# One tensor_tensor in place of several tensor_scalars for the one-hots of a two-network graph kernel

## The chip, the cores and the metric

The kernel runs on one NeuronCore of a Trainium2 chip (trn2). The metric is the device time of one execution in microseconds, lower is better. Before the change it was run three times: 6554.31, 6565.94 and 6573.42 us, median 6565.94.

## What is computed

There are 12,500 nodes with 128 features and 200,000 edges, each with a source, a target, a type from 0 to 8 and 16 attributes. Two networks follow each other, each with a residual and a layer norm:

```python
x = layernorm(x + gated(x, src, dst, type))      # one round of messages and a GRU cell
x = layernorm(x + gin(x, src, dst, attr))        # three layers
# gated: messages = segment_sum(h[src] @ W_msg.T + b_msg + embed[type], dst); GRU(messages, h)
# gin, layer 0: agg = segment_sum(h[dst] + ee, src); layers 1, 2: segment_sum(concat(h[dst], ee), src)
#   ee = attr @ enc_w + enc_b, with a self loop per node; then w1, batch norm, relu, w2, (relu)
```

Every sum over edges is a product with a one-hot matrix on TensorE: for a tile of 128 edges (one per partition), row e of the one-hot has a 1 in the column of e's node within its block of 128 nodes.

## The kernel before

The nodes are 98 blocks of 128, the edges 1563 tiles of 128. Five engine queues run programs that are written out by hand and wait for each other by semaphores. There is no planner: the order of each queue is the order of its program. The kernel has three stages.

**Sort and cells** (up to about 2105 us). The edges, sorted by target, are sorted by source. The tiles come in 25 windows; each window has up to 20 *rank groups* of GT = 4 tiles, 443 in all. For a rank group, DVE writes the one-hots of the 4 x 98 block numbers (`rank_onehot`, L1841, three buffers `OH`), TensorE counts with triangular matrices (`ranks_tensor`, L2452), DVE multiplies with the one-hots (L1890) and reduces (L1901). At the end of a window `window_places` (L1808, last instruction L1839) gives each edge its place, and POOL scatters the records of the window, one indirect DMA per tile (L2758). From the fourth window on DVE, TensorE and ACT also build, beside the ranks, the *cells*: matrices of edge counts between 512 sources and 128 targets. DVE makes the one-hots (L1865, L1871), TensorE multiplies them (L2479), ACT copies the product (L2271), the SP queue transposes it by DMA (L2856) and stores it.

**First sums** (about 2109 to 3083 us). The messages are summed in *slots*, each of four tiles (395 slots). For each slot DVE writes four one-hots of 256 columns and a small one-hot of the types (`first_onehots`, L2020). The first 52 blocks are *counted*: their sums came from the cells, only the types are summed here. For the others POOL gathers the rows of x, one indirect DMA per tile (L2773, 739 of them) into a ring of 16 slots, and TensorE sums them (L2590). DVE's program (L2041) writes the one-hots of slot k + 2 ahead of the node steps of slot k; every fourth slot brings a node block to its end, and its steps (sum, gates, row, norm) are spread over the slots behind it. With those steps come DVE operations on the GRU and the norm, some of which read PSUM.

**Layers** (about 3083 us to the end). Three layers of 25 groups of four blocks. TensorE multiplies the stored counts with the node rows (L2708, 52 columns of blocks in three bf16 parts). The edges that did not fit in the counts are gathered: POOL fetches their rows (L2791), three tiles to a *row group*, 882 row groups in all, into ten buffers `GL`. DVE writes the three one-hots of a row group (`rows_onehot`, L2057) into ten buffers `SL`, three row groups in a run for each block, and TensorE sums (L2678). A row group's buffers come free with its sums (`row_sum`), for POOL and DVE alike. In the first layer DVE also makes the one-hots of the attributes (L2076) and splits attributes into parts (L2083, L2087).

IOTM is an f16 tile of 7 x 14 block numbers at a pitch of 16; IO256 and IOTH are f16 tiles of 256 and 128 column numbers. KEY, DREL and RELA hold one f32 number for each edge. All lie in SBUF.

Of the kernel before, what the change touches and what calls it, by code (L numbers as in the profile page):

```python
# [12 lines left out]
P = 128  # L13
N = 12500
NB = 98
# [9 lines left out]
GT = 4  # L25
# [11 lines left out]
LT = 3  # L37
LR = 10
# [279 lines left out]
def tiles_of(q, tiles):  # L318
    return min(GT, tiles - GT * q)
# [33 lines left out]
def group_of(r):  # L353

    return next(x for x in GRP if x.group0 <= r < x.group0 + x.groups)
# [1082 lines left out]
def program(nc, x, dst, src, typ, ea, wmsgT, wihT, whhT, emb, bmsg, bih, bhh, encT, w1a, w1b, w2, pv, out):  # L1438
    ctx = ExitStack()
    with ctx:  # L1440
        def sb(name, shape, dt=F32, into=ctx):
            return into.enter_context(nc.sbuf_tensor(name, shape, dt))
# [3 lines left out]
        def sem(name):  # L1446
            made_sems.append(Sem(ctx.enter_context(nc.semaphore(name))))
            return made_sems[-1]
# [39 lines left out]
        IOTH = sb("IOTH", [P, P], F16)  # L1488
# [5 lines left out]
        RELA = sb("RELA", [P, NS], F32, quick)  # L1494
# [9 lines left out]
        DREL = sb("DREL", [P, C], F32, front)  # L1504
# [8 lines left out]
        IO256 = sb("IO256", [P, 256], F16, front)  # L1513
# [13 lines left out]
        IOTM = sb("IOTM", [P, 7, NB // 7 + 2], F16, front)  # L1527
# [32 lines left out]
        KEY = [big(80) for _ in range(2)]  # L1560
# [3 lines left out]
        OH = [big(GT * NB // 2).bitcast(F16).rearrange("p (c b) -> p c b", b=NB) for _ in range(3)]  # L1564
# [26 lines left out]
        SL = sb("SL", [P, LR, LT, P], BF16, layers)  # L1591
# [31 lines left out]
        hot = sem("rank_onehots")  # L1623
# [19 lines left out]
        q0_hot = sem("q0_onehots")  # L1643
# [35 lines left out]
        row_hot = sem("row_onehots")  # L1679
# [161 lines left out]
        def rank_onehot(v, w, i):  # L1841
            g = w.g0 + i
            if g >= 3:
                v.wait_ge(rank.sem, g - 2)
            for c in range(GT):
                at = GT * i + c
                got = v.tensor_scalar(OH[g % 3][:, c, :], IOTM[:, :, 0:NB // 7], KEY[w.q % 2][:, at:at + 1], None, ALU.is_equal)  # L1847
            got.then_inc(*hot.inc())

        def cells_vector(v, m):  # L1850
            x = UNITS[m]
# [22 lines left out]
        def sort_vector(v):  # L1874
            window_keys(v, WIN[0])
            rank_onehot(v, WIN[0], 0)
            rank_onehot(v, WIN[0], 1)
            for w in WIN:
                for i in range(w.groups):
                    g = w.g0 + i  # L1880
                    if i == 2 and w.q < 24:
                        window_keys(v, WIN[w.q + 1])
                    if g - 1 in XAT:
                        x_rest(v, XAT[g - 1])
                    if g - 2 in XAT:
                        x_low(v, XAT[g - 2])
                    v.wait_ge(rank.sem, g + 1)
                    if CARRY[g][0]:
                        v.tensor_copy(CAR[:, g % 2, :], PS[g % 2][:, (GT - 1) * NB:GT * NB]).then_inc(*car.inc())  # L1889
                    v.tensor_tensor(PRD[g % 2], PS[g % 2][:, 0:GT * NB].rearrange("p (c b) -> p c b", b=NB),  # L1890
                                    OH[g % 3][:, :, :], ALU.mult).then_inc(*prod.inc())
                    if i + 2 < w.groups:
                        rank_onehot(v, w, i + 2)
                    elif w.q < 24:
                        rank_onehot(v, WIN[w.q + 1], i + 2 - w.groups)
                    if w.q == 0 and 1 <= i < 7:
                        keys_vector(v, i - 1)
                    for m in UNIT_AT[g]:
                        cells_vector(v, m)
                    v.wait_ge(prod.sem, g + 1)  # L1900
                    v.tensor_reduce(RNK[w.q % 2][:, GT * i:GT * i + GT], PRD[g % 2], X, ALU.add).then_inc(*dve.inc())  # L1901
                    for x in PIECES:
                        if x.w is w and x.b == GT * (i + 1):
                            window_places(v, x)
                if w.q == 1:
                    order_vector(v)
# [113 lines left out]
        def first_onehots(v, q, hot, types):  # L2020

            n = tiles_of(q, C)
            for i in range(n):
                got = v.tensor_scalar(hot[:, i, :], IO256[:, :], DREL[:, GT * q + i:GT * q + i + 1], None, ALU.is_equal)  # L2024
            got.then_inc(*q0_hot.inc())
            v.tensor_tensor(types[:, 0:n, :], IO256[:, 0:9].unsqueeze(1).broadcast_to([P, n, 9]),
                            TYPF[:, GT * q:GT * q + n].unsqueeze(2).broadcast_to([P, n, 9]), ALU.is_equal).then_inc(*q0_hot.inc())

        def slot_onehots(v, k):
            q, dense, _ = SLOTS[k]  # L2030
            if dense:
                if q >= DR:
                    v.wait_ge(q0_sum.sem, COUNTED[q - DR] + 1)
                first_onehots(v, q, SXD[:, q % DR, :, :], OTD[:, q % DR, :, 0:9])
            elif dense is not None:
                r = q - QS0
                if r >= QR:
                    v.wait_ge(q0_sum.sem, GATHERED[q - QR] + 1)
                first_onehots(v, q, SX[:, r % QR, :, :], XG[:, r % QR, :, 3 * P:3 * P + 9])
# [17 lines left out]
        def rows_onehot(v, r):  # L2057

            x = group_of(r)
            g = r - x.group0  # L2060
            q = SQ * x.u + g
            if r >= LR:
                v.wait_ge(row_sum.sem, r - LR + 1)
            for i in range(LT):
                got = v.tensor_scalar(SL[:, r % LR, i, :], IOTH[:, :], RELA[:, LT * q + i:LT * q + i + 1], None, ALU.is_equal)  # L2065
            got.then_inc(*row_hot.inc())

        def cells_onehot(v, n):

# [34 lines left out]
        def layer_vector(v, k):  # L2104
# [97 lines left out]
            for c in range(x.nb):  # L2202
                if x.lay == 0 and x.block0 + c + 1 < NB:
                    cells_onehot(v, x.block0 + c + 1)
                if c == 0 and attrs:
                    attrs_rest(v, k + 1)
                while hot_so_far[0] < min(x.group0 + KQ * c + LEAD, x.group0 + x.groups if c == 0 else 3 * NB * KQ):
                    rows_onehot(v, hot_so_far[0])
                    hot_so_far[0] += 1
                if c == 0 and attrs:  # L2210
                    attrs_low(v, k + 1)
                if c == 1 and k:
                    rest()
                    if before < SG:
                        attr_rest()
                if c == 2 and k:
                    low()
                    if before < SG:
                        attr_low()
                rows_reduced(v, x, c)  # L2220
# [965 lines left out]
```

## Time and profile before

| | |
|---|---|
| median of three runs | 6565.94 us |
| the profiled execution | 6568.23 us |
| its span, first to last instruction | 6566.4 us |
| mean granted TensorE clock | 0.94 of full speed |
| PE busy | 5720.3 us (87%) |
| DVE busy | 3483.4 us (53%), 14291 instructions |
| ACT busy | 1430.1 us (22%) |
| POOL busy | 4778.4 us (73%), 4959 instructions |

The profile is of one execution on the chip. PE is TensorE's matmuls, DVE VectorE, ACT ScalarE, POOL GpSimd, SP the queue that issues most DMAs. L1847 is line 1847 of the kernel. "Busy" of a group of instructions counts time once where two of them overlap, "mean" is that of one instruction alone. The table of stretches gives the busy time and the number of instructions of each engine between two times; the waits name who ended an engine's idle time. "Issue" there is idle time for which the profile shows no wait. POOL's indirect DMAs are instructions of POOL: it makes the descriptors itself.

### The profile page before, as it was taken

To read this page: it belongs to the slowest core of one execution; us is meant where nothing else is said; L and a number is where in the kernel's file an instruction comes from. 1 tells how busy PE (TensorE), PEld (TensorE's weight loads), DVE (VectorE), ACT (ScalarE), POOL (GpSimd) and SP (SyncE) were. 2 spreads that over 40 slices of the span, in tenths; PEclk is the share of its full clock that TensorE was granted. 3 is DMA by queue.
4 is the path that set the end of the run, shared out by engine and by line. 5 is a ranking of instruction groups with operands and counts; after the bars stand their busy time and mean duration, and the time that the engine had idled before them with its cause. 6 is when DMAs were issued, how large, how long until landed. Compare 5 with 4: busy or idle time off the path is not lost.

```text
span 6566.4 us, 88590 instructions
## 1 busy us (share of the span) xinstructions
PE 5720.3 (87%) x28673; PEld 2819.7 (43%) x28807; DVE 3483.4 (53%) x14291; ACT 1430.1 (22%) x2862; POOL 4778.4 (73%) x4959
## 2 busy tenths in 40 slices
PE   4588888787875777875999999999999999999999
PEld 1243433333332444443444544444454444445444
DVE  8698888878775666665444445422222222222222
ACT  2134334343432222222222222200000000000000
POOL 6777777677777777775777777777777777777775
PEclk9999999999997777777999999999999999999999
DMA  7499999999997444445888888888888889888886
GB/s 267 97 244 248 246 245 249 249 246 246 247 246 180 122 120 121 117 122 150 242 256 256 240 255 251 257 263 256 250 252 251 258 250 274 245 250 246 255 246 191
DMA packets 1390703, 1478.15 MB, mean 225 GB/s; under 512 B 818695, under 2 KB 1131926, under 8 KB 1390246
## 3 DMA queue, kind: packets, MB, share of 16 engines
q1 hardware_dynamic: 1177750, 1123.36, 62.1%
q0 software_dynamic: 212496, 349.08, 20.8%
q8 instruction: 241, 3.95, 0.3%
q14 instruction: 216, 1.77, 0.1%
HBM read 1024.47 MB, written 280.48 MB: 199 GB/s over the span
## 4 chain that ended last, share of the span: by engine, by line
PE 56%; POOL 4%; DMA 3%; issue 2%; DVE 2%; ACT 1%; SPq 0%; DVEq 0%; ACTq 0%
PE ps L2708 36%; PE ps L2678 7%; POOL BIG L2773 4%; PE ps L2590 2%; PE ps L2641 2%; PE ps L2551 2%; PE ps L2552 1%; PE ps L2652 1%; PE ps L2653 1%; DMA RECL<-rec_q 1%; PE ps L2553 1%; DMA HP<-h_dense 1%; DVE BIG L2024 1%; DMA MS<-counts 0%; PE ps L2657 0%
## 5 line engine op out<-in xcount | busy, mean ns | idle before, releaser
L2791 POOL DMA_INDIRECT GL<-h_gathered,IDXA x2646 | 2564.7, 969 | 909.1 <-issue 764.7
L2708 PE MATMUL ps<-MS,HP 128*128 128x512 bf16 (+1 forms) x11700 | 2707.3, 376 | 33.1 <-DMA MS<-counts 21.0
L2758 POOL DMA_INDIRECT rec_q<-BIG x1563 | 1502.7, 961 | 598.5 <-issue 460.7
L2708 PEld LDWEIGHTS ps<-MS,HP 128*128 128x128 bf16 x11700 | 1132.5, 98 | 1257.2 <-issue 109.1
L2493 PE MATMUL ps<-MT,XPS 128*128 128x512 bf16 x3781 | 1098.2, 401 | 117.1 <-DMA XPS<-x_parts 33.1
L2271 ACT CAST MT<-ps 128x512 bf16<-128x512 f32 x1274 | 667.8, 597 | 1169.4 <-DMA BIG<-MT 958.3
L2773 POOL DMA_INDIRECT BIG<-x_parts,SRCq x739 | 706.1, 955 | 227.0 <-issue 220.3
L2479 PE MATMUL ps<-BIG 128*128 128x512 bf16 x1181 | 473.2, 401 | 286.5 <-ACT MT L2271 138.4
L2099 DVE TENSOR_REDUCE ROW<-ps 128x128 f32<-128x384 f32 x294 | 162.1, 552 | 961.2 <-PE ps L2678 961.2
L2678 PE MATMUL ps<-GL,SL 128*128 128x384 bf16 (+1 forms) x2646 | 594.3, 334 | 26.0 <-issue 26.0
L2493 PEld LDWEIGHTS ps<-MT,XPS 128*128 128x128 bf16 x3822 | 387.1, 102 | 507.5 <-issue 107.4
L1871 DVE TENSOR_SCALAR BIG<-I,BIG 128x516 bf16<-128x516 f16 x1274 | 524.2, 473 | 9.3 <-PE ps L2479 9.3
L2065 DVE TENSOR_SCALAR SL<-IOTH,RELA 128x128 bf16<-128x128 f16 x2646 | 472.4, 282 | 0.0
L2414 ACT ACTIVATE HID<-ps,SCL 128x512 f32<-128x512 f32 (+1 forms) x150 | 112.5, 766 | 1531.3 <-PE ps L2644 1510.7
L2678 PEld LDWEIGHTS ps<-GL,SL 128*128 128x128 bf16 x2646 | 259.1, 98 | 294.4 <-issue 27.4
L2590 PE MATMUL ps<-BIG 128*128 128x393 bf16 x1459 | 299.4, 361 | 78.9 <-DMA BIG<-x_parts,SRCq 78.8
L2479 PEld LDWEIGHTS ps<-BIG 128*128 128x128 bf16 x1274 | 129.6, 102 | 525.9 <-DVE BIG L1865 221.9
L2024 DVE TENSOR_SCALAR BIG<-IO,DREL 128x256 bf16<-128x256 f16 x1579 | 354.0, 302 | 0.1
L1847 DVE TENSOR_SCALAR BIG<-IOTM,BIG 128x98 f16<-128x98 f16 x1772 | 340.4, 254 | 0.0
L1865 DVE TENSOR_SCALAR BIG<-I,BIG 128x132 bf16<-128x132 f16 x1274 | 268.2, 273 | 0.5
L1889 DVE CAST CAR<-ps 128x98 f16<-128x98 f32 x429 | 108.9, 254 | 291.4 <-PE ps L2466 283.8
L1890 DVE TENSOR_TENSOR BIG<-ps,BIG 128x392 f32<-128x392 f32 x443 | 246.8, 557 | 15.1 <-PE ps L2466 15.1
(225 smaller groups left out, 4787.1 us busy)
## 6 DMA issues: line engine op xcount, KB each, us to landing
MS<-counts SPq DMA_DIRECT2D x936, 512.0 KB
counts<-BIG SPq DMA_DIRECT2D x312, 512.0 KB, 3.9
XPS<-x_parts SPq DMA_DIRECT2D x168, 384.0 KB, 5.1
GL<-h_gathered,IDXA POOLq DMA_INDIRECT x2646
rec_q<-BIG POOLq DMA_INDIRECT x1563
rec_q<-BIG SPq DMA_DIRECT2D x44, 490.0 KB, 10.5
HTI<-h_cols SPq DMA_DIRECT2D x72, 256.0 KB, 6.5
RECL<-rec_q SPq DMA_DIRECT2D x24, 520.0 KB, 6.5
```

Source lines behind the costliest of these rows:

```text
L1871: v.tensor_scalar(OHD[c % 8], I516[:, :, 0:172], DSF[k % 2][:, par, x.at + i:x.at + i + 1], None, ALU.is_equal).then_inc(*ohd.inc())
L2024: got = v.tensor_scalar(hot[:, i, :], IO256[:, :], DREL[:, GT * q + i:GT * q + i + 1], None, ALU.is_equal)
L2065: got = v.tensor_scalar(SL[:, r % LR, i, :], IOTH[:, :], RELA[:, LT * q + i:LT * q + i + 1], None, ALU.is_equal)
L2271: s.copy(MT[:, m % 3, 512 * i:512 * (i + 1)], PS[2 + c % 4][:, :]).then_inc(*mt_out.inc())
L2479: t.matmul(PS[2 + c % 4][:, :], OHS[m % 3][:, i, 0:P], OHD[c % 8][:, 0:512], start=True, stop=True).then_inc(*mt.inc())
L2493: got = t.matmul(PS[6 + x.j % 2][:, :], XPS[:, x.load % 3, i, part, :], MT[:, m % 3, 512 * i:512 * (i + 1)], start=4 * x.u + i + part == 0 ...
L2590: got = t.matmul(PS[b % 3][:, 0:393], SX[:, r, i, P * half:P * (half + 1)], XG[:, r, i, 0:393], start=q == 4 * b - 2 and i == 0, stop=q == ...
L2678: got = t.matmul(bank[:, 0:w], SL[:, r % LR, i, :], GL[:, r % LR, i, 0:w], start=at + i == 0, stop=at == KQ - 1 and i == LT - 1, skip_grou ...
L2708: got = t.matmul(bank[:, 0:w].rearrange("p (b c) -> p b c", c=P), HP[:, d, part, :], MS[:, i % MR, 0:x.nb, d % MB, :], start=d + part == 0 ...
L2758: g.indirect_dma_start(out=RAd, out_offset=bass.IndirectOffsetOnAxis(ap=POSI[:, c:c + 1], axis=0), in_=RECA[q % 3][:, c - a, :], in_offset ...
L2773: g.indirect_dma_start(out=XG[:, r % QR, i, 0:3 * P], out_offset=None, in_=XPd, in_offset=bass.IndirectOffsetOnAxis(ap=SRCi[:, GT * q + i: ...
L2791: g.indirect_dma_start(out=GL[:, r % LR, i, 0:3 * P], out_offset=None, in_=HGd[lay], in_offset=bass.IndirectOffsetOnAxis(ap=IDXA[:, a + i: ...
```

## The change

Three helpers wrote their one-hots tile by tile with `tensor_scalar`: an f16 row of numbers against one f32 number per partition. Each of them now makes one `tensor_tensor` with both inputs broadcast: the row of numbers is repeated for each tile, and the f32 number of each edge is repeated along its row. The output, its buffers and the semaphores stay the same: the last instruction of a group raised the semaphore before, the only one does now.

```diff
@@ rank_onehot
-            for c in range(GT):
-                at = GT * i + c
-                got = v.tensor_scalar(OH[g % 3][:, c, :], IOTM[:, :, 0:NB // 7], KEY[w.q % 2][:, at:at + 1], None, ALU.is_equal)
-            got.then_inc(*hot.inc())
+            key = KEY[w.q % 2][:, GT * i:GT * i + GT]
+            v.tensor_tensor(OH[g % 3][:, :, :].rearrange("p c (a b) -> p c a b", a=7),
+                            key.unsqueeze(2).unsqueeze(3).broadcast_to([P, GT, 7, NB // 7]),
+                            IOTM[:, :, 0:NB // 7].unsqueeze(1).broadcast_to([P, GT, 7, NB // 7]), ALU.is_equal).then_inc(*hot.inc())
@@ first_onehots
-            for i in range(n):
-                got = v.tensor_scalar(hot[:, i, :], IO256[:, :], DREL[:, GT * q + i:GT * q + i + 1], None, ALU.is_equal)
-            got.then_inc(*q0_hot.inc())
+            v.tensor_tensor(hot[:, 0:n, :], IO256[:, :].unsqueeze(1).broadcast_to([P, n, 256]),
+                            DREL[:, GT * q:GT * q + n].unsqueeze(2).broadcast_to([P, n, 256]), ALU.is_equal).then_inc(*q0_hot.inc())
@@ rows_onehot
-            for i in range(LT):
-                got = v.tensor_scalar(SL[:, r % LR, i, :], IOTH[:, :], RELA[:, LT * q + i:LT * q + i + 1], None, ALU.is_equal)
-            got.then_inc(*row_hot.inc())
+            v.tensor_tensor(SL[:, r % LR, :, :], RELA[:, LT * q:LT * q + LT].unsqueeze(2).broadcast_to([P, LT, P]),
+                            IOTH[:, :].unsqueeze(1).broadcast_to([P, LT, P]), ALU.is_equal).then_inc(*row_hot.inc())
```

The one-hots of the cells (L1865, L1871) and of the attributes (L2076) stay tensor_scalars.

## Rows read from the trace of the kernel before

**Rows 1.** POOL's indirect DMAs by line: durations in ns, smallest, median, largest.
```profile
L2758 POOL DMA_INDIRECT rec_q<-BIG x1563: 952/958/1733, 22.9 to 2105.7; - x196
...
L2773 POOL DMA_INDIRECT BIG<-x_parts,SRCq x739: 942/946/1414, 2108.9 to 3038.8; - x185
...
L2791 POOL DMA_INDIRECT GL<-h_gathered,IDXA x2646: 940/946/2482, 3083.5 to 6512.7; - x189
```

**Rows 2.** Waits of POOL, first sums: us in total, times, longest.
```profile
POOL BIG L2773 <- issue: 220.3, 717, 2.2
```

**Rows 3.** Table of stretches: sort twice, first sums, layers 1 and 2; busy us (instructions).
```profile
core 0: us, PE busy (x) PEld busy (x) DVE busy (x) ACT busy (x) POOL busy (x), PEclk, DMA share, GB/s
...
400.00:1100.00 700.00, 570.78 (x2735) 275.11 (x2788) 604.38 (x2224) 274.92 (x531) 503.04 (x526) 0.95 1.09 247
1200.00:1900.00 700.00, 556.01 (x2613) 264.63 (x2663) 557.32 (x2058) 272.69 (x531) 496.60 (x519) 0.94 1.09 246
2108.90:3040.00 931.10, 730.64 (x4128) 415.82 (x4128) 620.35 (x3070) 242.83 (x612) 706.08 (x739) 0.76 0.44 121
3083.00:4276.00 1193.00, 1145.77 (x6482) 567.60 (x6483) 574.28 (x2479) 277.44 (x554) 889.88 (x882) 0.98 0.85 253
4276.00:5396.00 1120.00, 1114.86 (x5332) 538.81 (x5331) 274.14 (x1124) 88.03 (x132) 838.85 (x882) 1.00 0.86 254
```

**Rows 4.** Waits of POOL, layer 1 and layer 2.
```profile
POOL GL L2791 <- PE ps L2678: 53.4, 67, 7.0
...
POOL GL L2791 <- PE ps L2678: 25.6, 43, 7.0
```

**Rows 5.** Waits of all engines, 400 to 1900 us.
```profile
ACT MT L2271 <- DMA BIG<-MT: 861.8, 260, 8.0
...
POOL rec_q L2758 <- DVE BIG L1839: 87.5, 17, 9.6
```

**Rows 6.** Groups of DVE instructions by shape: busy us, mean ns, idle before.
```profile
L2065 DVE TENSOR_SCALAR SL<-IOTH,RELA 128x128 bf16<-128x128 f16 x2646 | 472.4, 282 | 0.0
L2024 DVE TENSOR_SCALAR BIG<-IO,DREL 128x256 bf16<-128x256 f16 x1579 | 354.0, 302 | 0.1
L1847 DVE TENSOR_SCALAR BIG<-IOTM,BIG 128x98 f16<-128x98 f16 x1772 | 340.4, 254 | 0.0
...
L2083 DVE TENSOR_TENSOR ER<-RECL,EAP 128x1496 f32<-128x1496 f32 x25 | 42.9, 1717 | 85.8 <-ACT EAP L2401 85.7
...
L2018 DVE TENSOR_TENSOR PC<-RT,PC 128x512 bf16<-128x512 f32 x24 | 16.5, 686 | 28.7 <-ACT PC L2357 28.7
...
L2014 DVE TENSOR_TENSOR RT<-Y,PC 128x512 f32<-128x512 f32 x24 | 16.4, 682 | 3.1 <-ACT PC L2349 3.1
```

**Rows 7.** Timeline of DVE, two adjoining slots: start us, us, instructions.
```profile
2405.00 0.88 DVE L2024 TENSOR_SCALAR BIG<-IO,DREL 128x256 bf16<-128x256 f16 x4
2405.80 0.19 DVE L2026 TENSOR_TENSOR BIG<-IO,TYPF 128x36 bf16<-128x36 f16 x1
2405.91 0.96 DVE L2024 TENSOR_SCALAR BIG<-IO,DREL 128x256 bf16<-128x256 f16 x4
```

**Rows 8.** Timelines of DVE and POOL at 3271 us.
```profile
3271.32 1.72 DVE L2083 TENSOR_TENSOR ER<-RECL,EAP 128x1496 f32<-128x1496 f32 x1 [0.64 <-ACT EAP L2401]
...
3271.38 2.48 POOL L2791 DMA_INDIRECT GL<-h_gathered,IDXA  x1 [0.30 <-issue]
```

**Rows 9.** Timelines of DVE and POOL at 3198 us.
```profile
3198.48 0.68 DVE L2151 TENSOR_TENSOR PCL<-RL,PCL 128x512 bf16<-128x512 f32 x1
3199.08 0.67 DVE L2134 TENSOR_TENSOR TP<-TR,TP 17x512 bf16<-17x512 f32 x1
...
3198.89 1.69 POOL L2791 DMA_INDIRECT GL<-h_gathered,IDXA  x1 [0.30 <-issue]
```

**Rows 10.** Timelines of DVE and POOL at 131 us.
```profile
131.59 1.78 DVE L1782 TENSOR_TENSOR DREL<-DSTq,BIG 128x1563 f32<-128x1563 int32 x1
133.29 0.68 DVE L1794 TENSOR_TENSOR PC<-RT,PC 128x512 bf16<-128x512 f32 x1
...
132.80 1.40 POOL L2758 DMA_INDIRECT rec_q<-BIG  x1 [0.30 <-issue]
```

## The prediction

> **What bounds the kernel now.** I read the table of stretches first, then the waits of the POOL queue, then single instructions of POOL and DVE side by side.
>
> POOL issues one indirect DMA per tile of 128 edges. An undisturbed one takes 0.946 us in the later stages and 0.958 us in the sort [rows 1], and 0.307 us of issue lies between two (220.3 us over 717 [rows 2]): a period P of 1.25 us, 1.26 in the sort.
>
> - *First sums, 2108.9 to 3040.* 739 gathers in 931.1 us are 1.26 us each [rows 3]. POOL issues one behind the other; its only sizeable entry among the waits is issue [rows 2]. PE has 200 us of idle time there and DVE 311 [rows 3]. What POOL loses here, the kernel loses.
> - *Layers.* 882 gathers at 1.251 us are 1103 us; layer 1 takes 1193 us, layer 2 1120 [rows 3], and layer 3 repeats layer 2 (1117). PE is busy nearly all the time and sets the pace. POOL's waits for row sums (53.4 us 67 times, 25.6 us 43 times [rows 4]) include the usual 0.307 each, so its real slack is 33 us in the first layer and 12 in each later one, beside the lead that ten buffers give (eight full ones of three gathers, 8 x 3.75 = 30 us). Layer 1 also has long DVE operations that cost POOL time already (its sum is 1.009 us of busy time a gather against 0.951 in layer 2 [rows 3]).
> - *Sort and cells.* From 400 to 1100 and from 1200 to 1900 DVE's load falls from 604 to 557 us, because later windows have fewer rank groups, yet ACT does the same 531 copies and POOL 526 and 519 scatters [rows 3]. DVE's time is not the pace. ACT waits 861.8 us for transposes to free a cell buffer, and POOL waits 87.5 us over 17 windows (5.1 us a window) for places [rows 5].
>
> **The instructions.** The three new operations have a 4-byte operand and run at one element per cycle in any row that I can find: 1496 elements take 1717 ns, 512 take about 684 [rows 6], 1.05 ns an element. That gives 558 ns for 392 elements (rank), 1221 for 1024 (first sums), 550 for 384 (rows). One DVE instruction starts about 0.08 us before the end of the one ahead [rows 7], so DVE is held 0.48, 1.14 and 0.47 us. Before it was 340.4/443 = 0.77 us, 354.0/395 = 0.90 and 472.4/882 = 0.54 [rows 6]. DVE therefore gains 443 x 0.29 = 128 us in the sort at most, loses 395 x 0.24 = 95 us in the first sums, and gains 882 x 0.07 = 62 us in the layers. All three are covered: the sort by the transposes, the layers by PE, the first sums by POOL (95 us against 311 us of idle time). Were the first cover gone, the sort could give back POOL's waits for places, up to 88 us; without the last, the first sums would lose up to 95. PE's work, the semaphores and the DMA lists do not change; each group still raises its semaphore once, at the end of its last tile.
>
> **What the change does to POOL.** DVE's operation at 3271.32 has two inputs in SBUF and ends at 3273.04. POOL's gather that starts at 3271.38, inside it, lasts 2.48 instead of 0.95 us and ends 0.82 us behind DVE's end [rows 8]. So a gather needs something 0.946 - 0.82 = 0.126 us after its start at the latest, which an operation with two SBUF inputs holds until it ends. The old tensor_scalars do this hardly at all: the median of the 739 gathers among 1579 of them is still 946 ns [rows 1]. The new operations all have two SBUF inputs.
>
> The Trainium skill, "SBUF — State Buffer", section "Who interferes with whom", says that a DVE instruction with two SBUF inputs contends with GpSimd instructions that read SBUF, and that tensor_tensor was not seen to stall DMA since descriptors go through the write interface. By its last half the sum would be zero here (a rival below); the trace has the 2.48 us gather against it.
>
> An operation of duration d is exposed for h = d - 0.126: 1.095 us (first sums), 0.432 (rank), 0.424 (rows). At a random phase it costs POOL h*h/2P if h < P, and h - P/2 if h is longer.
>
> What is open is whether POOL gets in between two such operations that follow each other. The rows disagree. At 3198.89 a gather that began under L2151 waited until the end of L2134 behind it (3199.08 + 0.67 + 0.82 = 3200.57, as seen [rows 9]): kept out. At 132.80 a scatter that began under L1782 ended 0.83 us behind it, though L1794 had started at 133.29 [rows 10]: let in. So each term has two ends.
>
> 1. *First sums, let in.* 395 x 1.095^2 / 2.5 = 189 us. POOL's period grows with it; per gather d x (1.251 + d) = 395/739 x 0.5995, d = 0.218, 161 us in all, 0.41 an operation. Of a node's four slots two come directly behind each other (2405.00, 2405.91 [rows 7]); the gather released by the first reaches the port again 1.25 us later, some 0.1 us before the second ends. So (3 x 0.41 + 0.1)/4 x 395 = 131 us.
> 2. *First sums, kept out.* The 36-element operation behind each slot [rows 7] prolongs it to h = 1.2, and the two adjoining slots make one of 2.4. A node has 7.54 gathers (9.43 us): d x (9.43 + d) = 7.54 x (1.2^2 + 1.2^2 + 2.4^2)/2, d = 2.7, times 98 nodes 265 us.
> 3. *Layers, let in.* 882 x 0.424^2 / 2.5 = 63 us, 21 a layer: 33 us of slack cover layer 1; layers 2 and 3 exceed theirs by 9 each, which the lead of 30 covers. Zero.
> 4. *Layers, kept out.* DVE makes three row groups in a run: h = 0.47 + 0.47 + 0.55 - 0.126 = 1.36, cost 1.36 - 0.63 = 0.73, times 294 runs 215 us, 72 a layer: 39 over in layer 1, 60 in each later one, less the lead of 30: 129 us.
> 5. *Sort.* 443 x 0.432^2 / 2.52 = 33 us, 1.5 us a window against 5.1 us of waiting; a rank operation stands alone between operations that have at most one input in SBUF. Zero; some 4 us at most before the first cells, where the saved DVE time stands against it.
> 6. *Behind the last gather* some eight slots lie on the path: 8 x 0.24 = 2 us.
>
> I take the middle between let in and kept out, since one row speaks for each: 198 us in the first sums. In the layers the run of three then costs (0.21 + 0.73)/2 = 0.47, 46 us a layer: 13 over in layer 1, 34 and 34 in the others, less 30: about 50. Sum on the profiled execution (6568.2 us, span 6566.4): 6568 + 198 + 50 + 2 = 6818. The median of the three runs is 2 us lower: 6816, say 6815.
>
> **Rivals.**
> - *POOL is always let in.* 6566 + 131 + 2 = about 6700. For it: the port is free for a moment between two operations, and no gather of the first sums, where four tensor_scalars follow each other, lasted over 1.41 us [rows 1]. Against it: rows 9.
> - *POOL is always kept out.* 6566 + 265 + 129 + 2 = about 6960. Against it: rows 10.
> - *The operations do not hold POOL up,* because their second input is one element repeated, or the wait of rows 8 belongs to large f32 tiles. Then only the covered DVE terms are left: 6566, within 10 us. Against it: the contention appears for 512 as for 1496 elements, and the maximum among the gathers of the first sums is 1414 ns [rows 1], 0.47 above the median, with operations of 684 ns [rows 6].
> - *Faster: DVE does pace the sort.* 3 x 443 fewer instructions there, and POOL's waits for places shrink. It decides if cells come late because DVE is late; price up to 88 us, with no holding up elsewhere: 6480. Against it: the pace does not follow DVE's load [rows 3].
>
> The Trainium skill, "VectorE: DVE Perf Modes", section "Rules for kernel authors", advises fewer operations rather than fewer semaphores. That is this last rival's rule; here it holds for DVE's own time in two of three places.
>
> **How the numbers follow.** Middle 0.40, always let in 0.26, always kept out 0.22, no holding up 0.06, faster 0.06. A change under 0.3% (20 us) cannot be told from none here. Slower 0.88, same 0.06, faster 0.06. The range leaves out the last two cases (0.12) and some 0.08 at the outer sides of always let in and always kept out: 6660 to 6985; the middle's own is 6740 to 6880.
>
> **What would show it.** Right: DVE operations near 0.56, 1.22 and 0.55 us, the same for every instance; mean gather in the first sums 1.2 us instead of 0.955, with POOL's gaps still 0.31; that stage some 200 us longer, the sort's end where it was; in layers 2 and 3 PE waiting for gathers now and then. Wrong: gathers at 0.95 us beside the new operations (then no loss), a sort that ends over 20 us earlier (DVE was the pace), or PE's idle time unchanged in the layers (POOL is let in).

## The result and the profile after

The kernel after takes 6743.55 us (median of 8 runs, 6738.89 to 6755.77), the one before 6565.63 us in the same comparison: ratio 1.0271, 95% interval 1.026 to 1.0282, so 2.7% slower. The forecast was 6815 us with a range of 6660 to 6985: the direction and the cause (POOL waiting for operations with two SBUF inputs) came out; the size was 71 us too large, since the sum took a mean of two cases that occur at different places. The profiled execution took 6736.69 us, span 6734.9 (before 6568.23 and 6566.4).

The page of the kernel after, groups of instructions (count, busy us, mean ns, idle before). L2756, L2771 and L2789 are the three indirect DMAs of POOL, L2023 and L2063 the new operations of the first sums and of the layers:

```profile
L2789 POOL DMA_INDIRECT GL<-h_gathered,IDXA x2646 | 2681.8, 1014 | 856.2 <-issue 776.8
...
L2756 POOL DMA_INDIRECT rec_q<-BIG x1563 | 1530.7, 979 | 567.8 <-issue 456.1
...
L2771 POOL DMA_INDIRECT BIG<-x_parts,SRCq x739 | 837.0, 1133 | 227.1 <-issue 222.8
...
L2023 DVE TENSOR_TENSOR BIG<-IO,DREL 128x1024 bf16<-128x1024 f16 x395 | 478.7, 1212 | 0.0
...
L2063 DVE TENSOR_TENSOR SL<-RELA,IOTH 128x384 bf16<-128x384 f32 x882 | 438.0, 551 | 0.0
```

Durations after, by line (ns, smallest, median, largest), against [rows 1]:

```profile
L2756 POOL DMA_INDIRECT rec_q<-BIG x1563: 952/958/2088, 21.9 to 2103.1; - x196
...
L2771 POOL DMA_INDIRECT BIG<-x_parts,SRCq x739: 942/946/1936, 2106.3 to 3166.7; - x185
...
L2789 POOL DMA_INDIRECT GL<-h_gathered,IDXA x2646: 940/946/3828, 3212.5 to 6705.2; - x189
...
L1846 DVE TENSOR_TENSOR BIG<-BIG,IOTM x443: 550/557/628, 8.1 to 2036.2; 128x392 f16<-128x392 f32 x148
```

The medians of POOL have not moved; its tails have. An undisturbed gather costs the same, but many now stand behind something. POOL's busy time grows by 276 us (4778.4 to 5054.4), DVE's by 12. The table of stretches after (us; busy us and count of PE, PEld, DVE, ACT, POOL; granted clock, DMA share, GB/s), rows as in [rows 3] and layer 3 as the last:

```profile
400.00:1100.00 700.00, 557.48 (x2740) 271.47 (x2794) 571.05 (x1740) 274.48 (x532) 511.63 (x528) 0.97 1.09 248
1200.00:1900.00 700.00, 551.70 (x2629) 264.77 (x2682) 536.35 (x1679) 275.09 (x535) 508.82 (x523) 0.95 1.09 247
2106.30:3168.00 1061.70, 777.84 (x4128) 431.09 (x4128) 750.24 (x1905) 242.69 (x612) 836.84 (x739) 0.73 0.38 106
3212.50:4465.20 1252.70, 1180.08 (x6651) 582.44 (x6652) 576.14 (x1938) 280.92 (x560) 977.86 (x882) 0.97 0.82 245
4465.20:5587.50 1122.30, 1112.26 (x5276) 537.16 (x5275) 257.93 (x500) 87.03 (x129) 853.64 (x883) 1.00 0.86 253
5587.50:6706.00 1118.50, 1109.66 (x5277) 535.98 (x5275) 296.88 (x768) 63.84 (x101) 850.13 (x882) 1.00 0.84 251
```

Where the 168.5 us of span went, by the times at which POOL's lines begin and end in [rows 1] and here (layer 2 begins with the 883rd gather of the layers' line, at 4276.2 us before and 4465.2 after):

| stretch | before | after | difference |
|---|---|---|---|
| start to the first gather | 2108.9 | 2106.3 | -2.6 |
| first gather to the first of the layers | 974.6 | 1106.2 | +131.6 |
| layer 1 | 1192.7 | 1252.7 | +60.0 |
| layers 2 and 3 | 2237.5 | 2240.9 | +3.4 |
| behind the last gather | 52.7 | 28.8 | -23.9 |

The first sums and layer 1 lose. The last row shows part of it given back: the work left behind the last gather takes 24 us less, which fits a lead of POOL over TensorE that is used up.

How a gather is held up and released shows in the timelines of DVE and POOL of the kernel after. First sums:

```profile
2128.76 1.19 DVE L2023 TENSOR_TENSOR BIG<-IO,DREL 128x1024 bf16<-128x1024 f16 x1
2129.87 0.19 DVE L2025 TENSOR_TENSOR BIG<-IO,TYPF 128x36 bf16<-128x36 f16 x1
2129.98 1.22 DVE L2023 TENSOR_TENSOR BIG<-IO,DREL 128x1024 bf16<-128x1024 f16 x1
...
2129.51 1.26 POOL L2771 DMA_INDIRECT BIG<-x_parts,SRCq  x1 [0.30 <-issue]
2131.08 0.95 POOL L2771 DMA_INDIRECT BIG<-x_parts,SRCq  x1 [0.30 <-issue]
```

The first L2023 ends at 2129.95; the gather that began under it ends 0.82 us later, at 2130.77, although two more operations with two SBUF inputs had started meanwhile: let in. The next gather is 0.126 us old at about 2131.2, when the second L2023 ends, and takes 0.95. Layer 1:

```profile
3323.91 2.30 DVE L2074 TENSOR_SCALAR OHL<-IOTH,RECL 128x128 bf16<-128x128 f16 x13
3326.02 1.49 DVE L2063 TENSOR_TENSOR SL<-RELA,IOTH 128x384 bf16<-128x384 f32 x3
3327.43 0.68 DVE L2149 TENSOR_TENSOR PCL<-RL,PCL 128x512 bf16<-128x512 f32 x1
3328.03 0.67 DVE L2132 TENSOR_TENSOR TP<-TR,TP 17x512 bf16<-17x512 f32 x1
...
3326.46 3.07 POOL L2789 DMA_INDIRECT GL<-h_gathered,IDXA  x1 [0.30 <-issue]
```

This gather ends at 3329.53, 0.83 us behind the end of L2132, the fifth operation: kept out to the end of the run, 2.12 us lost. And layer 2, with the same five operations:

```profile
4503.73 0.56 DVE L2097 TENSOR_REDUCE ROW<-ps 128x128 f32<-128x384 f32 x1 [2.38 <-PE ps L2676]
4504.20 1.49 DVE L2063 TENSOR_TENSOR SL<-RELA,IOTH 128x384 bf16<-128x384 f32 x3
4505.61 0.69 DVE L2149 TENSOR_TENSOR PCL<-RL,PCL 128x512 bf16<-128x512 f32 x1
4506.21 0.67 DVE L2132 TENSOR_TENSOR TP<-TR,TP 17x512 bf16<-17x512 f32 x1
...
4504.37 1.20 POOL L2789 DMA_INDIRECT GL<-h_gathered,IDXA  x1 [0.30 <-issue]
```

Let in: it ends at 4505.57, 0.82 us behind the end of the first of the three (4504.75).

Counted over the whole trace: a *run* is two or more DVE operations with two SBUF inputs that follow each other without a pause or another operation between. A gather counts when it met a run, and it is put to the operation whose end lies nearest to its own end less 0.82 us. In the first sums all 274 were let in after the operation that they met, and they carry 133.8 us over 946 ns. In layer 1, 63 were kept out to the end of the run and 28 let in; in layer 2, 95 let in and none kept out; in layer 3, 83 and 3. So there is no middle between let in and kept out, but a place for each.

### The profile page after: what moved, and what is told of

Same layout as the page of the kernel before. It is cut to its first block, busy times and chain, and to the rows that moved or that the text cites. A ratio compares the mean times of both kernels' runs of the same rounds, so it can differ in the third digit from the quotient of the medians.

```text
span 6734.9 us, 84313 instructions
## 1 busy us (share of the span) xinstructions
PE 5750.4 (85%) x28673; PEld 2828.9 (42%) x28807; DVE 3495.9 (52%) x10014; ACT 1429.2 (21%) x2862; POOL 5054.4 (75%) x4959
## 4 chain that ended last, share of the span: by engine, by line
PE 43%; POOL 17%; issue 5%; DMA 3%; DVE 1%; ACT 0%; SPq 0%; DVEq 0%; POOLq 0%; ACTq 0%
PE ps L2706 30%; POOL BIG L2771 10%; POOL GL L2789 6%; PE ps L2676 5%; PE ps L2639 2%; DMA GL<-h_gathered,IDXA 1%; PE ps L2650 1%; PE ps L2651 1%; PE ps L2588 1%; PE ps L2549 1%; PE ps L2642 0%; PE ps L2655 0%; DMA BIG<-x_parts,SRCq 0%; PE ps L2550 0%; DMA RECL<-rec_q 0%
## 5 line engine op out<-in xcount | busy, mean ns | idle before, releaser
L2789 POOL DMA_INDIRECT GL<-h_gathered,IDXA x2646 | 2681.8, 1014 | 856.2 <-issue 776.8
L2756 POOL DMA_INDIRECT rec_q<-BIG x1563 | 1530.7, 979 | 567.8 <-issue 456.1
L2491 PE MATMUL ps<-MT,XPS 128*128 128x512 bf16 x3781 | 1076.6, 394 | 106.9 <-DMA XPS<-x_parts 32.1
L2771 POOL DMA_INDIRECT BIG<-x_parts,SRCq x739 | 837.0, 1133 | 227.1 <-issue 222.8
L1871 DVE TENSOR_SCALAR BIG<-I,BIG 128x516 bf16<-128x516 f16 x1274 | 523.9, 473 | 11.2 <-PE ps L2477 11.2
L2023 DVE TENSOR_TENSOR BIG<-IO,DREL 128x1024 bf16<-128x1024 f16 x395 | 478.7, 1212 | 0.0
L2588 PE MATMUL ps<-BIG 128*128 128x393 bf16 x1459 | 322.0, 378 | 146.8 <-DMA BIG<-x_parts,SRCq 146.1
L2063 DVE TENSOR_TENSOR SL<-RELA,IOTH 128x384 bf16<-128x384 f32 x882 | 438.0, 551 | 0.0
L2477 PEld LDWEIGHTS ps<-BIG 128*128 128x128 bf16 x1274 | 127.9, 100 | 558.6 <-issue 242.7
L2588 PEld LDWEIGHTS ps<-BIG 128*128 128x128 bf16 x1459 | 152.2, 108 | 284.7 <-DMA BIG<-x_parts,SRCq 171.0
L1865 DVE TENSOR_SCALAR BIG<-I,BIG 128x132 bf16<-128x132 f16 x1274 | 269.2, 274 | 0.5
L1890 DVE TENSOR_TENSOR BIG<-ps,BIG 128x392 f32<-128x392 f32 x443 | 246.7, 557 | 13.2 <-PE ps L2464 13.2
```

The lines of the kernel that those rows point to most:

```text
L1871: v.tensor_scalar(OHD[c % 8], I516[:, :, 0:172], DSF[k % 2][:, par, x.at + i:x.at + i + 1], None, ALU.is_equal).then_inc(*ohd.inc())
L2023: v.tensor_tensor(hot[:, 0:n, :], IO256[:, :].unsqueeze(1).broadcast_to([P, n, 256]), DREL[:, GT * q:GT * q + n].unsqueeze(2).broadcast_to ...
L2063: v.tensor_tensor(SL[:, r % LR, :, :], RELA[:, LT * q:LT * q + LT].unsqueeze(2).broadcast_to([P, LT, P]), IOTH[:, :].unsqueeze(1).broadcas ...
L2477: t.matmul(PS[2 + c % 4][:, :], OHS[m % 3][:, i, 0:P], OHD[c % 8][:, 0:512], start=True, stop=True).then_inc(*mt.inc())
L2491: got = t.matmul(PS[6 + x.j % 2][:, :], XPS[:, x.load % 3, i, part, :], MT[:, m % 3, 512 * i:512 * (i + 1)], start=4 * x.u + i + part == 0 ...
L2588: got = t.matmul(PS[b % 3][:, 0:393], SX[:, r, i, P * half:P * (half + 1)], XG[:, r, i, 0:393], start=q == 4 * b - 2 and i == 0, stop=q == ...
```

## The experiments

The theory at the start: POOL waits for the second SBUF input of the new operations, and each of the three edits pays by its own place. Rivals are named with each run. "Port" in the recorded expectations is a name for what a gather waits for; the runs show the wait and its length, not what it consists of. "Before" in a diff means that the rest is the kernel before, "after" the kernel after.

**One edit at a time.** Before, with one of the three helpers changed.

`first_only`:

```diff
@@ before: first_onehots
-            for i in range(n):
-                got = v.tensor_scalar(hot[:, i, :], ...)
-            got.then_inc(*q0_hot.inc())
+            v.tensor_tensor(hot[:, 0:n, :], ...).then_inc(*q0_hot.inc())
```

> The kernel before with the change in first_onehots alone. Theory (the new operation holds a port that POOL's gathers need, and POOL paces the first sums): gathers of the first sums at 1.13 us instead of 0.955, issue gaps unchanged, that stage 130 us longer, the layers as before: 6685 to 6710 us. Rival (the stage is longer because DVE's own time grew by 0.24 us a slot): the same total, but gathers stay at 0.95 us and POOL's idle gaps grow. Rival (the parts add up differently): under 6660.

Measured 6698.42 us, ratio 1.0199 (1.0181 to 1.0217).

`rows_only`:

```diff
@@ before: rows_onehot
-            for i in range(LT):
-                got = v.tensor_scalar(SL[:, r % LR, i, :], ...)
-            got.then_inc(*row_hot.inc())
+            v.tensor_tensor(SL[:, r % LR, :, :], ...).then_inc(*row_hot.inc())
```

> The kernel before with the change in rows_onehot alone. Theory: the first layer 55 to 65 us longer since POOL is kept out through whole runs of operations there, layers 2 and 3 within 5 us, less the lead that POOL had at the end: 6600 to 6625 us. Rival (the layers are paced by PE and ten buffers cover POOL's loss, and the cost of the change is all in the first sums): 6566.

Measured 6604.31 us, ratio 1.0058 (1.0041 to 1.0075).

`rank_only`:

```diff
@@ before: rank_onehot
-            for c in range(GT):
-                got = v.tensor_scalar(OH[g % 3][:, c, :], ...)
-            got.then_inc(*hot.inc())
+            v.tensor_tensor(OH[g % 3][:, :, :]..., ...).then_inc(*hot.inc())
```

> The kernel before with the change in rank_onehot alone. Theory (the transposes pace the sort; DVE's 0.29 us a group and POOL's 33 us of delays are both covered): 6555 to 6570 us. Rival (DVE paces the sort): 6480 to 6540. Rival (POOL's delays lengthen the sort): 6580 to 6600.

Measured 6572.64 us, ratio 1.0008 (0.9998 to 1.0017).

Groups of POOL in `first_only`, in `rows_only` and in `rank_only`, the line that the edit touches:

```profile
L2772 POOL DMA_INDIRECT BIG<-x_parts,SRCq x739 | 840.0, 1137 | 227.0 <-issue 224.0 <-PE ps L2589 1.5 <-PE ps L2575 1.5
```

```profile
L2790 POOL DMA_INDIRECT GL<-h_gathered,IDXA x2646 | 2683.4, 1014 | 857.9 <-issue 776.6 <-DMA h_cols<-XT 46.2 <-PE ps L2677 34.8
```

```profile
L2758 POOL DMA_INDIRECT rec_q<-BIG x1563 | 1531.2, 980 | 571.6 <-issue 462.2 <-DVE BIG L1839 100.8 <-DVE BIG L1890 8.5
```

Each mean is within 4 ns of that of the kernel after (1133, 1014, 979), so the three edits hardly touch each other, and their ratios add up to 2.65% of the 2.71%. In `first_only` POOL's idle time before the gathers is 227.0 us as before, so the rival of DVE's own time falls: the gathers themselves are longer. The rank edit lengthens the scatters by 28 us (1502.8 us of busy time without it, in `first_only`) and the kernel not measurably (the time is 2.6 us above the expected range, and the interval holds 1): POOL waits 27 us less for places instead (L1839, 127.9 us in `first_only`, 100.8 here). The sort's DVE time fell by 89 us (1653 to 1564 us up to its end, before and after) and bought nothing either. The other two losses are paid, first sums and layer 1.

**What makes POOL wait.** Before, with one unused operation of 384 elements behind the tensor_scalars of each row group: once a tensor_tensor (two SBUF inputs, mean 547 ns), once a tensor_reduce (one SBUF input, mean 543 ns).

`plus_two_inputs`:

```diff
@@ before: rows_onehot, at its end
+            v.wait_ge(dve.sem, dve.total)
+            v.tensor_tensor(JUNK[:, :, :], RELA[...] repeated, IOTH[...] repeated, ALU.is_equal).then_inc(*dve.inc())
```

> The kernel before with one more tensor_tensor of 384 elements behind each row group's three tensor_scalars, both inputs in SBUF, its output unused. Theory (port): mean gather of the layers from 0.969 us to 0.99 or more, POOL's delays 64 us larger or more. Whether a lone operation between tensor_scalars keeps POOL out to the end of the run is open: then 1.03 us. Rival (time on DVE, not the port): 0.969.

Measured 6620.57 us, ratio 1.0082 (1.0065 to 1.0099).

`plus_one_input`:

```diff
@@ before: rows_onehot, at its end
+            v.wait_ge(dve.sem, dve.total)
+            v.tensor_reduce(JUNF[:, 0:3], RELA[:, 0:384] as 3 x 128, X, ALU.add).then_inc(*dve.inc())
```

> The kernel before with one more tensor_reduce of 384 elements behind each row group's three tensor_scalars: as much DVE time as the tensor_tensor, but one input; its output is unused. Theory (port): mean gather of the layers stays at 0.969 us, time 6566 within 10 us. Rival (time on DVE): the same as with two inputs.

Measured 6574.55 us, ratio 1.0013 (1.0003 to 1.0023).

Groups of POOL, the layers' gathers, of the first and of the second:

```profile
L2796 POOL DMA_INDIRECT GL<-h_gathered,IDXA x2646 | 2691.0, 1017 | 859.2 <-issue 790.6 <-DMA h_cols<-XT 45.9 <-PE ps L2683 22.7
```

```profile
L2795 POOL DMA_INDIRECT GL<-h_gathered,IDXA x2646 | 2568.2, 971 | 912.2 <-issue 773.9 <-PE ps L2682 92.3 <-DMA h_cols<-XT 46.0
```

The same line takes 2562.8 and 2566.5 us in `first_only` and `rank_only`, whose layers are those of before. So the same DVE time in the same place costs POOL some 126 us with two SBUF inputs and 2 to 5 with one. The wait does not belong to DVE's load. The two operations differ in their output as well (384 elements against 3). The kernel after settles that: L1890, in the sort, is a tensor_tensor of as many elements as the new L1846 and takes as long, but one of its inputs lies in PSUM (`ps`):

```profile
L1890 DVE TENSOR_TENSOR BIG<-ps,BIG 128x392 f32<-128x392 f32 x443 | 246.7, 557 | 13.2 <-PE ps L2464 13.2
```

Of the 133 scatters that began under an L1890, at least 126 ns before its end, none lasted over 20 ns more than the undisturbed 958. Of the 149 that began so under an L1846, 140 did, 28 us in sum. So the wait belongs to the second input in SBUF. The Trainium skill, "SBUF — State Buffer", section "Who interferes with whom", has this rule for GpSimd instructions that read SBUF, and the rows of the two runs agree. Its remark there that tensor_tensor was not seen to stall DMA does not hold for these indirect DMAs: their mean is 971 ns beside the tensor_reduce and 1017 beside the tensor_tensor.

**Layer 1: the order of DVE's queue.** In layer 1 the run of row one-hots stands behind the 13 attribute one-hots of a block (L2074); in layers 2 and 3 there are none. After, with the run moved ahead of them:

`rows_ahead`:

```diff
@@ after: the layers' DVE program, for each block
-                if x.lay == 0 and x.block0 + c + 1 < NB:
-                    cells_onehot(v, x.block0 + c + 1)
-                if c == 0 and attrs:
-                    attrs_rest(v, k + 1)
                 while hot_so_far[0] < ...:
                     rows_onehot(v, hot_so_far[0])
                     hot_so_far[0] += 1
+                if c == 0 and attrs:
+                    attrs_rest(v, k + 1)
+                if x.lay == 0 and x.block0 + c + 1 < NB:
+                    cells_onehot(v, x.block0 + c + 1)
```

> The changed kernel with the run of row one-hots ahead of the 13 attribute one-hots instead of behind them. Theory (a run of operations with two SBUF inputs that starts without a gap behind a tensor_scalar of the attribute one-hots keeps POOL out to its end; behind another operation POOL gets in after the first): POOL's delays in the first layer fall from 143 to 80 to 100 us, that layer is 40 to 60 us shorter: 6685 to 6705 us. Rival (the first layer's long delays come from its other work, its tiles or its transfers): unchanged, 6744.

Measured 6691.63 us, ratio 1.0194 (1.0176 to 1.0212): 52 us less than after. Table of stretches of `rows_ahead`, layer 1:

```profile
3210.70:4401.20 1190.50, 1147.89 (x6517) 570.54 (x6518) 568.72 (x1911) 277.96 (x555) 921.76 (x883) 0.98 0.85 254
```

The layer takes 1190.5 us, as before the change, and POOL is busy 921.8 us instead of 977.9. Of the gathers that met a run there, 18 were kept out and 60 let in, where it was 63 and 28. The instructions are the same, but two things differ: what stands ahead of a run and how long it is. In the kernel after, 45 of the 97 runs in layer 1 go on with one or two more operations of two SBUF inputs (as L2149 and L2132 above); with the run moved, the attribute one-hots or a pause follow instead, and nearly all runs end after three. Part of the 52 us may be this. Among runs of exactly three operations the count turns as well: 37 kept out and one let in before the move, 10 and 63 behind it.

**What ahead of the run decides.** The first guess was the form of the instruction ahead: the attribute one-hots are tensor_scalars of 128 contiguous f16 elements, in layer 2 a reduction stands there. After, with one unused tensor_scalar ahead of each block's run in layers 2 and 3, contiguous or in a strided shape:

`two_port_ahead`:

```diff
@@ after: the layers' DVE program, ahead of the rows' loop
+                if x.lay:
+                    v.wait_ge(dve.sem, dve.total)
+                    v.tensor_scalar(JUNK[:, 0, :], IOTH[:, :], RELA[:, 0:1], None, ALU.is_equal).then_inc(*dve.inc())
```

> The changed kernel with one tensor_scalar of 128 f16 elements (the form of the attribute one-hots, output unused) directly ahead of each run of row one-hots in layers 2 and 3. Theory (a run that starts without a gap behind such a tensor_scalar keeps POOL out to its end): POOL's delays in layers 2 and 3 rise from 17 to 60 to 75 us each, the kernel is some 90 to 110 us slower: 6835 to 6855 us. Rival (the first layer's long delays have another cause): unchanged within 10 us, 6744.

Measured 6755.81 us, ratio 1.0291 (1.0267 to 1.0314).

`one_port_ahead`:

```diff
@@ after: the same place
+                    v.tensor_scalar(JUNK[:, 0, 0:120], IOTH[:, 0:126] as 3 x 42, of each 40, RELA[:, 0:1], None, ALU.is_equal)
```

> As before it, but the tensor_scalar ahead of each run reads 3 x 40 f16 elements at a pitch of 42, a shape as that of the cells' one-hots, which show no delays by POOL. Theory (it is not tensor_scalar as such but the form that uses both of DVE's port pairs): POOL's delays stay at 17 us a layer, 6744 within 10 us. Rival (any tensor_scalar ahead of the run does it): as with the other, 6835 to 6855.

Measured 6757.81 us, ratio 1.0293 (1.0274 to 1.0311).

The guess fell: both shapes cost the same 12 to 14 us, where it had some 100 for the first and no change within 10 us for the second. Behind the contiguous one 125 gathers were let in and 19 kept out. The 19 all lie in layer 3, and the operation that they met had six or more instructions ahead of it that DVE had begun without a pause (each starts at least 50 ns before the end of the one ahead; with itself, seven); the unused instruction made an existing stream one longer. The strided one did the same: counting also the gathers that met the second of three operations, 20 were kept out there, all in layer 3 behind six or seven such instructions (the text of `ten_cut` below has ten). That gave the next theory: the length of the stream.

**The length of the stream.** Ten unused tensor_scalars in the same place, once contiguous, once strided:

`ten_wide`:

```diff
@@ after: the same place
+                if x.lay:
+                    v.wait_ge(dve.sem, dve.total)
+                    for i in range(10):
+                        got = v.tensor_scalar(JUNK[:, i, :], IOTH[:, 0:56], RELA[:, 0:1], None, ALU.is_equal)
+                    got.then_inc(*dve.inc())
```

> The kernel after, with ten unused tensor_scalars of 56 contiguous float16 elements, back to back, ahead of the row one-hots of each block in layers 2 and 3. With a single unused tensor_scalar there (two_port_ahead), 125 of 144 gathers that met a run behind it were let in after the operation they met, and the 19 that were kept out to the run's end all stood behind seven or more instructions that VectorE had begun without a pause; in layer 1, where the runs stand behind 13 such instructions, 37 of 37 are kept out. Theory A, what decides is how many instructions VectorE has issued without a pause: the gathers that meet the three-operation runs of layers 2 and 3 are now kept out, some 150 of them by about 0.5 to 1.0 us more, so 6740 + 75 to 150 = 6815 to 6890 us, and the gathers of layers 2 and 3 last 35 + 75 to 150 us over the undisturbed 946 ns in sum. Rival B, it is the runs' length or their place in layer 1: nothing but the small shift that one dummy gave, 6745 to 6775 us. Either outcome here is compared with ten_cut.

Measured 6881.2 us, ratio 1.0478 (1.0457 to 1.0498).

`ten_cut`:

```diff
@@ after: the same place, in the loop
+                        got = v.tensor_scalar(JUNK[:, i, 0:54], IOTH[:, 0:66] as 3 x 22, of each 18, RELA[:, 0:1], None, ALU.is_equal)
```

> The same with ten unused tensor_scalars of 3 x 18 strided float16 elements, the shape in which the single dummy of one_port_ahead left 148 of 158 gathers let in. Theory A (the number of instructions issued without a pause decides, whatever their shape): the same as ten_wide, 6815 to 6890 us. Theory C (the contiguous shape of the instructions ahead decides): ten_wide 6815 to 6890 us and this one 6745 to 6775 us. Rival B: both 6745 to 6775 us.

Measured 6878.96 us, ratio 1.0474 (1.0453 to 1.0494).

Both as the theory of the stream says, 135 to 138 us more than after, and shape again does not matter. Tables of stretches, layer 2, of `ten_wide` and of `ten_cut`:

```profile
4463.90:5652.40 1188.50, 1128.80 (x5290) 535.28 (x5289) 400.34 (x1480) 87.03 (x129) 919.83 (x882) 0.99 0.81 240
```

```profile
4464.80:5651.90 1187.10, 1124.95 (x5290) 534.19 (x5289) 402.43 (x1480) 87.03 (x129) 918.42 (x883) 0.99 0.81 240
```

POOL is busy 65 to 66 us longer than in the kernel after (853.64), and the layer is as much longer; DVE's added 142 to 145 us leave it idle for two thirds of the layer. In layers 2 and 3 of `ten_cut` 172 gathers were kept out and one let in. Timeline of `ten_cut`, at the same place of layer 2 as above:

```profile
4502.76 1.56 DVE L2209 TENSOR_SCALAR JUNK<-IOTH,RELA 128x54 bf16<-128x54 f16 x10
...
4504.24 1.49 DVE L2064 TENSOR_TENSOR SL<-RELA,IOTH 128x384 bf16<-128x384 f32 x3
...
4505.34 2.40 POOL L2796 DMA_INDIRECT GL<-h_gathered,IDXA  x1 [0.30 <-issue]
4505.64 0.69 DVE L2150 TENSOR_TENSOR PCL<-RL,PCL 128x512 bf16<-128x512 f32 x1
4506.24 0.67 DVE L2133 TENSOR_TENSOR TP<-TR,TP 17x512 bf16<-17x512 f32 x1
```

The gather ends at 4507.74, 0.83 us behind L2133 at the end of the run; in the kernel after one that met this run was let in.

**The first sums: shorter operations.** After, with the operation of a slot cut in pieces of two tiles (512 elements) or of one (256):

`first_by_two`:

```diff
@@ after: first_onehots
-            v.tensor_tensor(hot[:, 0:n, :], ...).then_inc(*q0_hot.inc())
+            for i in range(0, n, 2):
+                e = min(i + 2, n)
+                got = v.tensor_tensor(hot[:, i:e, :], ...)
+            got.then_inc(*q0_hot.inc())
```

> The changed kernel with the operation of the first sums cut in two of 512 elements. Theory (POOL waits for the end of the operation that it meets, the cost of an operation grows with the square of its exposed time of duration less 0.126 us): an exposed 0.56 us instead of 1.09, POOL's delays in that stage 80 to 95 us instead of 138: 6695 to 6710 us. Rival (POOL is kept out through both halves): 6740 to 6755. Rival (DVE's time in that stage is what counts): slower by 0.06 us x 395, 6765.

Measured 6664.26 us, ratio 1.0152 (1.0135 to 1.0169): 79 us less than after.

`first_by_one`: the same with a step of one tile.

```diff
@@ first_by_two: first_onehots
-            for i in range(0, n, 2):
-                e = min(i + 2, n)
+            for i in range(0, n, 1):
+                e = min(i + 1, n)
```

> The changed kernel with the operation of the first sums cut in four of 256 elements, one a tile. Theory: an exposed 0.29 us, POOL's delays in that stage 45 to 65 us: 6655 to 6680 us. Rival (kept out through a slot's four): 6745 to 6790. Rival (DVE's own time counts): DVE is held some 0.22 us a slot longer than by the one operation, 6800 or more.

Measured 6689.21 us, ratio 1.0186 (1.0169 to 1.0203).

POOL's gathers of the first sums, groups of `first_by_two` and of `first_by_one`:

```profile
L2774 POOL DMA_INDIRECT BIG<-x_parts,SRCq x739 | 757.1, 1024 | 227.0 <-issue 220.9 <-PE ps L2577 4.3 <-PE ps L2591 1.8
```

```profile
L2774 POOL DMA_INDIRECT BIG<-x_parts,SRCq x739 | 785.5, 1063 | 227.1 <-issue 221.6 <-PE ps L2577 3.3 <-PE ps L2591 2.1
```

Twice the instructions for the same one-hots take 80 us off POOL (837.0 to 757.1) and 79 off the kernel. A piece takes 684 ns; a gather that is let in behind one asks again 1.25 us later, when the other is over. This may be why the gain exceeds the expectation; it was not tested by itself. Four pieces (417 ns each) miss their expectation on the other side: 34 gathers were kept out to the end of the run and 11 for part of it, 37 us between them, where `first_by_two` has none. All 34 stand behind six or more instructions begun without a pause, but some 90 that stood so were let in; why these and not those is open. The Trainium skill, "VectorE: DVE Perf Modes", section "Rules for kernel authors", advises to minimize the number of DVE operations; here the kernel with two for a slot beats the one with one (6664.26 against 6743.55 us).

None of these kernels beats the one before.

## Why the prediction was right and wrong

- *DVE's durations.* Right: 557, 1218 and 551 ns at the median for the forecast 558, 1221 and 550. DVE's own changes are covered in all three places, as forecast: `rank_only`, POOL's idle time before the gathers of the first sums (227.0 us before, 227.1 after), and 142 us more DVE time in layer 2 of `ten_wide` that adds no more than POOL lost there.
- *What POOL loses and why.* Right: a gather ends 0.82 us behind the end of an operation with two SBUF inputs, also where the second is one number repeated (the rival "no holding up" falls with `first_only`, `rows_only` and `plus_one_input`). The rival "faster" falls with `rank_only`.
- *Term 1, let in, 131 us: right.* POOL's busy time in the first sums grows by 130.8 us (706.08 [rows 3] to 836.84), all 274 gathers that met a run were let in, and `first_only` costs the kernel 131 us. Two parts of the working were off and cancel: in the trace of after an operation that stands directly behind another costs POOL next to nothing (forecast 0.1 us), the others 0.48 us each (forecast 0.41).
- *Term 2, kept out, 265 us: does not occur.* No gather of the first sums was kept out.
- *The step that failed is the mean of the two:* 198 us "since one row speaks for each". [rows 9] and [rows 10] were two outcomes of one mechanism that goes one way at each place, so the mean described no place. [rows 9] is a row of layer 1, where POOL is kept out; it was applied to the first sums as well. Of the 71 us by which the forecast was high, 67 are this term. That 6743.55 lies just inside the range given for the middle (6740 to 6880) does not speak for the middle: gathers were let in in the first sums and kept out in layer 1, and the sum of the two happens to fall there.
- *Terms 3 and 4, the layers.* The sum of about 50 us came out near (60 + 3 - 24 = 39), but not by its working, which spread 46 us of POOL over each layer. Layer 1 is kept out: POOL gains 88 us (889.88 to 977.86). Kept out was 72, for runs of three operations; many runs there are longer. Less the 33 us of slack, the 88 give 55 of the 60 measured. Layers 2 and 3 are let in: 15 us in layer 2 (838.85 to 853.64; let in was 21), paid from slack and lead. The price of kept out stood in layer 2 once the stream was made long: `ten_wide` has 919.83 there, 81 us over before.
- *The lead.* Right in kind: 30 us was taken for it, and the time behind the last gather shrinks by 24.
- *The sort.* Right: 28 us of POOL against the forecast 33, no time in the kernel. That the sort ended 2.6 us earlier is within what `rank_only` can tell.
- *Signs to look for.* "Mean gather 1.2 us in the first sums" was 1.133, the let-in figure; "PE waiting for gathers now and then in layers 2 and 3" was 9.9 us in three waits, so nearly not:

The waits of PE in layers 2 and 3 of the kernel after (us in total, times, longest):

```profile
PE ps L2676 <- DMA GL<-h_gathered,IDXA: 9.9, 3, 5.0
```

## What to carry to other kernels

Before merging DVE operations into one with two SBUF inputs, look at what POOL does beside it: if POOL issues indirect DMAs back to back and sets the pace, as in the first sums here, each such operation costs POOL the time that is left of it when a gather begins, and the tensor_scalars that disappeared gave nothing back. Two halves can be cheaper than one whole, and the place of a run in DVE's queue can matter as well as its length: in the layers, behind a pause a gather was let in after one operation, behind a dozen short instructions it waited for the whole run. Where two rows of a trace show different outcomes of one mechanism, ask first what differs between their places, and price each place by its own row.

## What the runs showed that was not expected

How long DVE has begun instructions without a pause goes with whether POOL gets in between two operations. In the layers of the kernel after, gathers that met a run behind at most five such instructions were let in 201 times of 201; behind eleven or more they were kept out 63 times of 63. In `ten_wide` and `ten_cut` together it was 49 of 49 and 468 of 470. Between (six to ten) both occur: 19 of 20 kept out in `two_port_ahead`, 3 of 8 in the kernel after. In `rows_ahead` all 18 that were kept out in layer 1 stand behind eleven or more. Two cases go against it: at one place of layer 2, in `two_port_ahead` and in `rows_ahead`, a gather was kept out with two instructions and with one ahead by this count; four more stand before those at gaps of 34 to 35 ns, so it is not settled what counts as a pause. The shape of the instructions ahead made no difference (6881.2 and 6878.96 us).

What stays open: whether it is their number or the time since the last pause, since the unused instructions changed both; and why the rule does not carry over to the first sums, where the few gathers behind long streams were let in (26 of 26 behind six or more in the kernel after), and some kept out only when the operations were cut in four. No run separates these.
